# An attention block on eight cores: the prologue rebuilt by channel tile, and four low splits moved to GpSimd

## What was changed

Image 0 is normalised tile by tile. The group means come from a TensorE product with an averaging matrix, in place of two VectorE transposes; a scale and a shift per channel replace the centring. The high part of image 0 is made by ScalarE straight from `x_sb`, and a float32 copy lies in `probs`. The low part of each mixw half, and the products of tile 0, no longer wait for tile 1. The first 128 columns (HEAD) of the first mix are split ahead of the rest. The value fold is made half before and half behind the first scores, its splits in block 0. Image 1's statistics move from the prologue to blocks 0 and 1, and its group mean, scale and high parts stand one block later (`norm_step`). The shift and scale also serve the later images, so GpSimd's addition for image 1 goes; GpSimd gets the low splits of blocks 0 to 3 in its place. The warm-up matmuls are 16 and 10 in place of 28. The order of the loads stays.

```diff
-WARM = 28
+WARM = 16
+REWARM = 10
+HEAD = 128
+POOL_SPLITS = 4
...
         def norm_step(b):
-            return MEAN_STEP if b else 0
+            return MEAN_STEP if b else MEAN_STEP - 1
...
         @block.scalar
-            act.wait_ge(mixw_done, 1)
-            nc.scalar.mul(mixw_hi[:], ps_fold[:, 0], SCALE).then_inc(fold_hi, 1)
             act.wait_ge(vectors_loaded, DMA_INC)
-            for half in range(HALVES):
...
+            first_high(0, 0, first_hi_ready)
+            rest_scale(0)
+            first_high(1, 0, h_hi_ready)
+            for k in range(CT):
+                act.wait_ge(mixw_done, k + 1)
+                nc.scalar.mul(mixw_hi[:, k], ps_mixw[:, k], SCALE).then_inc(mixw_hi_ready, 1)
+            first_high(0, 1, first_hi_ready)
+            rest_scale(1)
+            first_high(1, 1, h_hi_ready)
             for task in PROLOGUE:
-                task_high(task)
-            act.wait_ge(valw_done, 1)
-            nc.scalar.copy(valw_hi[:], ps_fold[:, 1]).then_inc(fold_hi, 1)
+                head_high(task)
+            for task in PROLOGUE:
+                rest_high(task)
...
         @block.gpsimd
+            def split_low(g):
+                pool.wait_ge(pT_hi_ready, g + 1)
+                nc.gpsimd.tensor_tensor(turned(pT_lo, g), arrived(g), turned(pT_hi, g).bitcast(F32),
+                                        ALU.subtract).then_inc(early_lo_ready, 1)
...
                 if c in POOL_NORMS:
                     for t in range(CT):
-                        norm_low(c, t, slice(0, N) if c else slice(BANK, N))
+                        norm_low(c, t)
+                        split_low(t)
+                    for g in range(CT, POOL_SPLITS):
+                        split_low(g)
...
         @block.vector
-            for t in range(CT):
-                channel_stats(0, t)
-            group_stats(0)
-            group_scale(0)
...
-            for t in range(CT):
-                channel_stats(1, t)
...
+            first_half_stats(0, 0)
+            first_half_stats(0, 1)
+            first_moments(0)
+            first_variance(0)
+            first_half_stats(1, 0)
+            first_scale(0)
+            first_half_stats(1, 1)
+            first_moments(1)
+            first_norm(0)
+            first_variance(1)
+            first_low(0)
+            mixw_low(0)
+            first_scale(1)
+            first_norm(1)
+            mixw_low(1)
+            first_low(1)
+            for t in range(CT):
+                rest_low(t)
+            for task in PROLOGUE:
+                head_low(task)
+            for task in PROLOGUE:
+                rest_of_low(task)
...
-                if 0 <= g - LOW_LAG < BLOCKS:
+                if POOL_SPLITS <= g - LOW_LAG < BLOCKS:
                     split_low(g - LOW_LAG)
...
         @block.tensor
+            keep_warm(WARM)
+            group_first(0)
+            keep_warm(REWARM)
             pe.wait_ge(qk_loaded, DMA_INC)
-            fold(ps_fold[:, 0], 0, qkv_rows[:, CT:2 * CT]).then_inc(mixw_done, 1)
+            fold(ps_mixw, 0, 0, 0, qkv_rows[:, CT:2 * CT])
+            group_first(1)
+            fold(ps_mixw, 0, 1, 0, qkv_rows[:, CT:2 * CT]).then_inc(mixw_done, 1)
+            for t in range(CT):
+                last = fold(ps_mixw, 1, t, 0, qkv_rows[:, CT:2 * CT])
+            last.then_inc(mixw_done, 1)
+            first_mix()
             pe.wait_ge(v_loaded, DMA_INC)
             pe.wait_ge(proj_loaded, DMA_INC)
-            fold(ps_fold[:, 1], 2 * CT, projT).then_inc(valw_done, 1)
-            pe.wait_ge(fold_lo, 1)
-            first_mix()
+            for t in range(CT):
+                fold(ps_valw, 0, t, 2 * CT, projT)
...
                     scores(g)
+                if g == 0:
+                    for t in range(CT):
+                        last = fold(ps_valw, 1, t, 2 * CT, projT)
+                    last.then_inc(valw_done, 1)
```

More of the change, by code:

```diff
@@ L93, in attention_block @@
         valw_lo = sb("valw_lo", [P, CT, C], F32R)
-        warm = sb("warm", [P, P])
+        averaging = sb("averaging", [P, P])
+        eps_column = sb("eps_column", [P, 3])
+        first_stats = sb("first_stats", [P, CT, 3])
+        first_var = sb("first_var", [P, CT])
+        first_rstd = sb("first_rstd", [P, CT])
+        first_gain = sb("first_gain", [P, CT])
+        first_shift = sb("first_shift", [P, CT])
         x_sb = sb("x_sb", [P, CT, N])
@@ L150, in attention_block @@
         valw_done = sem("valw_done")
-        fold_hi = sem("fold_hi")
-        fold_lo = sem("fold_lo")
+        valw_hi_ready = sem("valw_hi_ready")
+        valw_lo_ready = sem("valw_lo_ready")
+        blank_ready = sem("blank_ready")
+        averaging_ready = sem("averaging_ready")
+        mixw_hi_ready = sem("mixw_hi_ready")
+        mixw_lo_ready = sem("mixw_lo_ready")
+        first_aggregated = sem("first_aggregated")
+        first_stats_ready = sem("first_stats_ready")
+        first_grouped = sem("first_grouped")
+        first_var_ready = sem("first_var_ready")
+        first_rstd_ready = sem("first_rstd_ready")
+        first_gain_ready = sem("first_gain_ready")
+        first_shift_ready = sem("first_shift_ready")
+        first_scaled = sem("first_scaled")
+        rest_scaled = sem("rest_scaled")
+        head_hi = sem("head_hi")
+        head_lo = sem("head_lo")
         bn_ready = sem("bn_ready")
@@ L240, in value_place, with lows_done @@
             return (QB * b + quarter) % VALUE_RING
+        def lows_done(blocks):
+            if blocks <= POOL_SPLITS:
+                return early_lo_ready, blocks
+            return pT_lo_ready, blocks - POOL_SPLITS
         def pair_moves(g):
@@ L349, in norm_high, with first_high, rest_scale, head_high @@
             def norm_high(c, t):
-                act.wait_ge(centred, CT * c + t + 1)
-                nc.scalar.activation(h_hi[:, c % 2, t], x_of(c)[:, t], ACT.Identity,
-                                     bias=gain_b[:, t:t + 1]).then_inc(h_hi_ready, 1)
+                act.wait_ge(normed, CT * (c - 1) + t + 1)
+                nc.scalar.copy(h_hi[:, c % 2, t], x_of(c)[:, t]).then_inc(h_hi_ready, 1)
+            def first_high(half, t, ready):
+                cols = slice(half * BANK, (half + 1) * BANK)
+                act.wait_ge(first_shift_ready, t + 1)
+                nc.scalar.activation(h_hi[:, 0, t, cols], x_sb[:, t, cols], ACT.Identity,
+                                     bias=first_shift[:, t:t + 1], scale=first_gain[:, t:t + 1]).then_inc(ready, 1)
+            def rest_scale(t):
+                cols = slice(BANK, N)
+                act.wait_ge(first_shift_ready, t + 1)
+                nc.scalar.activation(h_first[:, t, cols], x_sb[:, t, cols], ACT.Identity,
+                                     bias=first_shift[:, t:t + 1], scale=first_gain[:, t:t + 1]
+                                     ).then_inc(rest_scaled, 1)
+            def head_high(task):
+                act.wait_ge(task_done, count[task])
+                nc.scalar.copy(task_target(task, mix_hi, val_hi)[:, 0:HEAD], bank_of(task)[:, 0:HEAD]
+                               ).then_inc(head_hi, 1)
+            def rest_high(task):
+                act.wait_ge(head_lo, count[task])
+                nc.scalar.copy(task_target(task, mix_hi, val_hi)[:, HEAD:], bank_of(task)[:, HEAD:]
+                               ).then_inc(task_hi, 1)
             def split_high(g):
@@ L435, in channel_stats @@
             def channel_stats(c, t):
+                dve.wait_ge(x_loaded[c], DMA_INC)
                 for half in range(HALVES):
[L437 to L440, removed]
                     nc.vector.bn_stats(bn[:, t, half], x_of(c)[:, t, half * BANK:(half + 1) * BANK]
@@ L444, in channel_stats, with first_half_stats, first_moments @@
                 nc.vector.bn_aggr(chan[:, :, t], bn[:, t]).then_inc(chan_ready, 1)
+            def first_half_stats(t, half):
+                dve.wait_ge(first_loaded[t][half], DMA_INC)
+                nc.vector.bn_stats(bn[:, t, half], x_sb[:, t, half * BANK:(half + 1) * BANK]).then_inc(bn_ready, 1)
+            def first_moments(t):
+                mean, second, minus_mean = (first_stats[:, t, k:k + 1] for k in range(3))
+                dve.wait_ge(bn_ready, HALVES * (t + 1))
+                nc.vector.bn_aggr(first_stats[:, t, 0:2], bn[:, t]).then_inc(first_aggregated, 1)
+                dve.wait_ge(first_aggregated, t + 1)
+                nc.vector.scalar_tensor_tensor(second, mean, mean, second, ALU.mult, ALU.add
+                                               ).then_inc(first_stats_ready, 1)
+                nc.vector.tensor_scalar(minus_mean, mean, -1.0, None, ALU.mult).then_inc(first_stats_ready, 1)
@@ new lines, in first_variance, with first_scale @@
+            def first_variance(t):
+                dve.wait_ge(first_grouped, t + 1)
+                nc.vector.tensor_scalar(first_var[:, t:t + 1], ps_stats[:, t, 0:1], ps_stats[:, t, 2:3],
```

(115 more changed lines are left out.)

72 lines of the change are left out of this document (39 added, 33 removed).

## The computation

```python
h = group_norm(x, norm_w, norm_b)               # 8 groups of 32 channels, eps 1e-5
qkv = einsum('oc,bchw->bohw', qkv_w, h)         # 256 channels, N = 32*32 = 1024 pixels
q, k, v = split(qkv, 3, axis=1)
attn = einsum('bnc,bcm->bnm', q, k) * C ** -0.5
attn = softmax(attn, axis=-1)
out = einsum('bnm,bmc->bnc', attn, v)
proj = einsum('oc,bchw->bohw', proj_w, out) + proj_b
return x + proj
```

## The kernel as it stood

| | before |
|---|---|
| time, median of 3 runs (lowest to highest), us | 259.91 (259.07 to 270.48) |
| span of the profiled core, us | 243.9 |
| spans of the eight cores, us | 242.4 to 243.9 |
| granted TensorE clock of the cores | 0.999 to 1.000 |
| TensorE (PE) busy, us | 234.4 (96%) |
| VectorE (DVE) busy, us | 177.9 (73%) |
| ScalarE (ACT) busy, us | 131.6 (54%) |
| GpSimd (POOL) busy, us | 11.3 (5%) |
| PE busy in 15 to 20 us | 3.03 of 5 us |
| PE busy in 40 to 60 us | 17.99 of 20 us |
| PE busy in 60 to 80 us | 20.00 of 20 us |
| PE busy in 80 to 240 us | 159.60 of 160 us |

### Its profile

One profiled execution on the slowest core, in us unless ns is written; L12 is line 12 of the kernel. 1 busy time (PEld: TensorE's weight loads), 2 busy tenths in 40 slices (PEclk: granted clock), 3 DMA queues, 4 the chain that ended last, 5 costly groups with the idle time before them and its releaser, 6 DMA issues.

```text
span 243.9 us, 3571 instructions; the slowest of 8 cores (242.4 to 243.9 us)
## 1 busy us (share of the span) xinstructions
PE 234.4 (96%) x1152; PEld 197.7 (81%) x1152; DVE 177.9 (73%) x252; ACT 131.6 (54%) x174; POOL 11.3 (5%) x13
## 2 busy tenths in 40 slices
PE   7888999988999999999999999999999999999995
PEld 7866888776888888888888888888888888888785
DVE  1579788899888875979788875979556955678331
ACT  2052568986757536585557536585565556654100
POOL 0000005800000000000000000000000000000000
PEclk9999999999999999999999999999999999999999
DMA  5930007577564319862675319352684368448741
GB/s 115 283 118 1 3 10 163 95 211 213 98 164 59 113 16 234 210 153 80 120 184 106 112 20 233 94 97 78 124 217 67 112 122 214 69 123 186 194 172 44
DMA packets 16929, 30.63 MB, mean 126 GB/s; under 512 B 1680, under 2 KB 3984, under 8 KB 16912
## 3 DMA queue, kind: packets, MB, share of 16 engines
q1 hardware_dynamic: 16768, 30.41, 51.7%
q10 hardware_dynamic: 144, 0.00, 0.0%
HBM read 9.44 MB, written 4.19 MB: 56 GB/s over the span
## 4 chain that ended last, share of the span: by engine, by line
PE 70%; DVE 9%; issue 8%; ACT 6%; DMA 4%; SPq 1%; DVEq 0%; POOL 0%; ACTq 0%; POOLq 0%
PE ps_out L599 10%; PE ps_out L600 10%; PE ps_out L601 10%; PE ps_scores L599 10%; PE ps_scores L601 9%; PE ps_scores L600 9%; PE ps_task L601 4%; PE ps_task L600 4%; PE ps_task L599 4%; DMA x_sb<-x 3%; DVE neg_max L490 2%; ACT probs L392 2%; DMA moved<-flipped 2%; DVE bn L441 1%; ACT pT_hi L361 1%
## 5 line engine op out<-in xcount | busy, mean ns | idle before, releaser
L392 ACT ACTIVATE probs<-ps_scores,neg_max 128x1024 f32<-128x1024 f32 x32 | 35.7, 1115 | 46.3 <-DVE neg_max L490 46.2
L490 DVE TENSOR_REDUCE neg_max<-ps_scores 128x1 f32<-128x1024 f32 x32 | 39.1, 1221 | 26.9 <-PE ps_scores L601 26.7
L599 PE MATMUL ps_scores<-h_hi,mix_hi 128*128 128x512 f32 x128 | 50.3, 393 | 2.4 <-DVE mix_lo L479 1.8
L399 ACT ACTIVATE probs<-probs,row_inv 128x1024 f32<-128x1024 f32 x32 | 36.9, 1154 | 28.0 <-DVE row_inv L495 27.8
L600 PE MATMUL ps_scores<-h_lo,mix_hi 128*128 128x512 f32 x128 | 49.9, 390 | 0.0
L601 PE MATMUL ps_scores<-h_hi,mix_lo 128*128 128x512 f32 x128 | 49.9, 390 | 0.0
L599 PE MATMUL ps_out<-pT_hi,val_hi 128*128 128x512 f32 (+1 forms) x112 | 43.0, 384 | 0.4 <-DVE pT_lo L485 0.4
L600 PE MATMUL ps_out<-pT_lo,val_hi 128*128 128x512 f32 (+1 forms) x112 | 42.9, 383 | 0.0
L601 PE MATMUL ps_out<-pT_hi,val_lo 128*128 128x512 f32 (+1 forms) x112 | 42.8, 382 | 0.0
L485 DVE TENSOR_TENSOR pT_lo<-moved,pT_hi 128x1024 fp32r<-128x1024 f32 x32 | 38.3, 1199 | 3.0 <-ACT pT_hi L361 3.0
L511 DVE STREAM_TRANSPOSE flipped<-probs 128x1024 f32<-128x1024 f32 x32 | 39.5, 1234 | 0.8 <-ACT probs L399 0.8
(11 more groups left out here) (63 smaller groups left out, 264.5 us busy)
## 6 DMA issues: line engine op xcount, KB each, us to landing
moved<-flipped SPq DMA_DIRECT2D x60, 256.0 KB, 4.7
y<-x SPq DMA_DIRECT2D x8, 512.0 KB, 7.3
out<-y SPq DMA_DIRECT2D x7, 512.0 KB, 5.4
x_sb<-x SPq DMA_DIRECT2D x2, 1024.0 KB, 7.0
x_sb<-x SPq DMA_DIRECT2D x4, 256.0 KB, 5.4
y<-x SPq DMA_DIRECT2D x1, 1024.0 KB, 10.8
moved<-flipped SPq DMA_DIRECT2D x8, 128.0 KB, 3.1
flipped<-qkv_w SPq DMA_DIRECT2D x1, 512.0 KB, 8.0
```

Of the source, the lines that this page charges most:

```text
L392: nc.scalar.activation(probs[:, s].rearrange("p (d j a) -> p d j a", d=QUARTERS, a=Q), by_quarter, ACT.Exp, bias=neg_max[:, s:s + 1], accu ...
L399: nc.scalar.mul(probs[:, s], probs[:, s], row_inv[:, s:s + 1]).then_inc(scaled, 1)
L490: nc.vector.tensor_reduce(neg_max[:, g % 2:g % 2 + 1], ps_scores[:, g % 2], AX_X, ALU.max, negate=True).then_inc(max_ready, 1)
L599: nc.tensor.matmul(dst, w_hi, m_hi, start=start, stop=False)
```

## Timing with the edit

The kernel now needs 1.6% more time.

The changed kernel takes 263.97 us (median of 5 runs, 262.77 to 264.97), the kernel before 259.60 on the same chip: 4.4 us more, a ratio of 1.016 with a 95% interval of 1.010 to 1.023. It is slower, clear of noise (whether by more than 2% is not settled), and outside the forecast range.

The account below looks back on a forecast made before the run. TensorE was taken to bound the kernel almost everywhere, leaving the stretch up to image 1's first scores to move the time. Sum -1.2 + 1.2 + 0.4 - 1.3, about 0.9 us off 259.91: 259.1 us, range 257.2 to 261.3.

Parts of the forecast that it names:

- The prologue: Before image 1: tile-by-tile work starts first scores at 17.9 us, 2.2 us earlier; after half the value fold 1.2 us left.
- a debt of VectorE: Image 0: the first maximum moves to about 20.7 us, but VectorE then owes image 1's statistics, 3.4 us.
- The late image: Image 1 normalised one block later: second high part at about 48 us, image ready at about 50.7 against about 49.1.
- the 0.4 that the sum charged: Late image 1: some 0.4 us lost beyond the returned 1.2 us.
- its 1.2: Prologue lead of 1.2 us left at the next block, which the late image 1 was to return in full.
- The credit of 1.3 us for a freed VectorE: Image 0: VectorE loses four splits of 1.2 us, removing waits of 0.8 and 0.5 us.
- The 0.5 us of it for an exponential: Image 0: part of the VectorE credit, 0.5 us of waiting for an exponential removed.
- The 0.8 us for the mix's low part: Part of the VectorE credit: the 0.8 us wait for the mix's low part removed.
- The strongest way to the other side: GpSimd, norm parts and splits in one queue, delivers image 1 or fourth split 2 us later; TensorE waits, 261.2 us.

## Review

### Why the prediction was wrong

**The main cause.** The change puts the normalisation of image 1 one block later, and its first mix, at a fixed place in TensorE's queue, waits for it. With this one part alone put into the kernel before, the time rose from 245.65 to 252.64 us; the whole change took 250.48 beside it on the same chip, whose clock is at 0.99 to 1.00 (full clock, below), and the whole change with this part put back 247.19 against 245.31 on another one. In the trace of the change the second low part of image 1 is ready at 51.74 us where before had it at 49.34, TensorE stands idle for 2.8 us and then runs 6 us at clock 0.50.

**What bounds the kernel.** That TensorE sets the time from about 60 us on, so that what counts is when the first scores of image 1 start, was right for most of it. They started 4.4 us later in the first pair of traces. With both kernels at full clock, by the medians of eight cores, the maximum of block 8 came 3.1 us late of the 4.4 us that the spans differ. Another 0.95 us comes between blocks 8 and 31 and was not in the forecast.

**The prologue.** Forecast were first scores 2.2 us earlier and 1.2 us left for the next block. On the slowest cores of the first pair it was 1.7 and 0.7 us. But the slowest core of before had begun among the latest: by the medians of eight cores the lead is 0.6 us in that pair and 1.0 us at full clock, and the next block's scores are 0.4 and 0.05 us later than before. The mechanism was right for the first scores, and the size less than half. That the lead would be eaten by the statistics of image 1 was in effect said too, as a debt of VectorE: with the late normalisation put back and both statistics in block 0, the median maximum of block 0 came 1.2 us earlier, that of block 1 0.9 us later and that of block 8 0.9 us later than before.

**The late image: the first step that failed.** The prediction put the second high part at about 48 us, and it came at 48.01. It then had image 1 ready at about 50.7, for which it left out ScalarE's own pass of 1.06 us: 48.01 and 1.06 and GpSimd's 2.38 are 51.45, and 0.3 more went to the split that GpSimd was still in. The other end was set 0.2 us too early as well: before had image 1 ready at 49.34, not at about 49.1. The start of the first mix of image 1 moved by 2.4 us (49.48 to 51.89) in the first pair and by 3.3 us at full clock (medians of 48.8 and 52.1), not by the 0.4 that the sum charged after cancelling its 1.2 against the prologue. The cancelling was wrong: the next block's lead was not there by the medians, and a lead that ends in a wait gives nothing to set against the wait.

**The credit of 1.3 us for a freed VectorE: the second step that failed, in part.** The 0.5 us of it for an exponential lay ahead of the first mix of image 1, where TensorE now waits for `h_lo` anyway, and that wait did not go but grew, from 0.5 to 1.1 us. The 0.8 us for the mix's low part lay behind it and did come: that wait went from 0.8 to 0.2 us, and with matmuls put into the idle time, so that the clock stayed up, the way from the first mix of image 1 to the maximum of block 8 took 9.1 us against 10.3 or more before. In the changed kernel the slower clock took it back.

**The clock, which the prediction put at nothing: the third step that failed.** TensorE had been idle for 2.8 us when its matmuls came 0.43 us apart instead of 0.23, for 6 us: 15 matmuls, 0.20 us each, 3.0 us. On the chip that gave the kernel before full clock, the fall behind that wait cost 1.4 to 2.9 us on six cores; on the other two the clock had fallen earlier, behind a wait of 2.5 us for an exponential. No wait of TensorE in the kernel before was longer than 1.5 us, and its clock never fell. With ten matmuls put into the idle time seven of eight cores of the profiled execution stayed at 1.000, and the ratio to before was 1.012 in place of 1.021. The Trainium skill, "TensorE: Matmul & The Clock Gate", Part 1, has a half-rate state of 1.2 GHz that idle time brings on; the 0.50 of this trace agrees.

**The strongest way to the other side** named GpSimd's queue, which holds norm parts and splits, as what delivers late, for 261.2 us. The direction was right and the place, `h_lo` of image 1, too. With the splits given back to VectorE, GpSimd stood idle until ScalarE had the high part, TensorE's wait was still 3.9 us and the time 252.19 us against 245.31, so the queue is not the reason. Its 261.2 us are 2.8 short of the measured time; it had no term for the clock.

**What stays open.** With the normalisation put back where it was, the rest of the change is still 0.7% slower than before, 1.9 us by the medians of the eight spans (244.9 against 243.0). About half of it, 0.9 us, is there at the maximum of block 8. The other half lies between the maxima of blocks 8 and 31: at full clock the kernels with the old prologue take 154.42 to 154.45 us for this on every core, those with the new one 155.36 to 155.38, and that with the splits on VectorE 155.00 to 155.02, for the same matmuls, while TensorE is busy for 159.2 us or more of the 160 us from 80 us on. Of the 23 steps from one maximum to the next, four are 0.3 to 0.4 us longer and a few are shorter. No run took the parts of the change apart here, so the cause is not known. How far before runs below clock 1.000 on the first chip was not seen in a trace either, so how much of the 4.4 us measured there is the clock's level is open; on a chip at full clock the change lost 4.8 us.

### What to carry to other kernels

Work that feeds a later stage is not free because it is "in the loop": find the instruction at a fixed place in the bounding engine's queue that needs it, add up the whole chain to it, each engine's own pass included, and compare with when that queue arrives. An existing wait of 0.7 us on exactly this item says that there is no slack at all. And a head start in the prologue is worth only what survives to the place where the bounding engine takes over; here, with the late normalisation put back, a lead of 1.2 us at block 0 was a lag of 0.9 us at block 8. Compare all the cores, not the slowest of each trace: the slowest core of before flattered the new prologue by about 1 us. A wait of TensorE of this length has to be priced with the slow stretch behind it: here 2.8 us of waiting carried 3.0 us of loss at half clock, and 1.4 to 2.9 us on the cores of another chip.

### What the runs showed of the hardware

- The clock fell to 0.50 in or behind idle times of 2.1 to 5.9 us and stayed there for about 3 to 7 us: on seven cores in the first profile of the change and on all eight with the change at full clock, with the late normalisation alone and with the splits on VectorE. It did not always fall: with the inserted matmuls it stayed at 1.00 on seven cores, and core 3 of the first profile of the change waited 2.9 us for `h_lo` and is at 1.00 behind it:

```profile
52.00:54.00 2.00, 0.14 (x1) 0.17 (x2) 1.43 (x3) 2.00 (x5) 2.00 (x2) 1.00 0.00 0
54.00:56.00 2.00, 2.00 (x9) 1.62 (x10) 1.71 (x2) 1.91 (x4) 2.00 (x1) 1.00 0.26 55
```

- A level of 0.81 showed in the traces of the first chip only: the change had stretches of 0.81 and of 1.00 from 43 us on, with a mean of 0.90 from 80 to 240 us, while on a second chip the same eight-core program ran at 1.00 there. The Trainium skill, "TensorE: Matmul & The Clock Gate", Part 1, names a level of 13/16 (0.8125) of a peak-current limiter; the 0.81 agrees. The profiles on two other chips, with no level of 0.81 in this stretch and means of 0.99 to 1.00, show that a dense eight-core kernel need not meet it.
- One kernel at two clocks differs by more than the change does: before took 259.6 us on one chip and 245.3 and 245.7 on two others, so a time of one chip is no measure for the time of another.
